# Cross attention of a decoder block on one Trainium2 core: a third pair of weight buffers and a reordered TensorE step

## The chip, the cores and the metric

The kernel runs as one program on one core of a Trainium2 chip. The metric is the device time of one execution in microseconds (us); three executions of the kernel before gave 686.88, 688.14 and 689.22, median 688.14.

## The reference

One pre-norm decoder block on x of shape (4, 512, 128): self attention with 16 heads of 64, cross attention with 16 heads of 8 on a context of 154 tokens, and a gated feed-forward part. Each adds its result to x. What matters here is the cross attention, whose softmax runs over the heads (axis 1), not over the keys:

```python
Qh, Kh, Vh = (split_heads(Q), split_heads(K), split_heads(V))
energy = jnp.einsum('bhqd,bhkd->bhqk', Qh, Kh) * scale
attn = jax.nn.softmax(energy, axis=1)
out = jnp.einsum('bhqk,bhkd->bhqd', attn, Vh)
out = out.transpose(0, 2, 1, 3).reshape(b, -1, D_MODEL)
return out @ Wo_w.T + Wo_b
```

For one query and one key, 16 energies (one a head) are normalised against each other.

## The kernel before, in words

Every engine has its own instruction list, written out in the order in which it runs; semaphores named in the code (`x_exp2`, `x_low`, ...) tie the engines together, and a wait stops all that is queued behind it on its engine. The self attention fills the span up to about 375 us, norms and queries follow to about 440 us, then comes the cross attention (about 440 to 600 us) and then the gates and the feed-forward part.

The cross attention works in **units** of 64 queries for all 16 heads, a tile of 128 keys x 1024 (16 heads x 64) in two of the eight PSUM banks. Three such slots (`slot_of`, L267, banks 0 to 5) are used in turn, bank 6 takes the weighted products, bank 7 the projections. There are 40 units: 8 "left" ones (`UL`, L257; units 0 to 7) hold the last 26 keys of all four batches side by side, 32 (`UM`) hold the first 128 keys of one batch. Two main units make a tile of 128 queries. A unit w goes through these operations:

1. TensorE `energies(w)` (L1310): 16 matmuls (64 small ones for a left unit). It waits for `x_exp2`, that is for the second exponential of unit w-3, which used the same slot.
2. VectorE `max_heads(w)` (L875): maximum over the heads (tile `xm`).
3. TensorE `shift_max(w)` (L1329): two matmuls add minus the maximum in PSUM.
4. ScalarE `exp_first(w)` (L615): exponentials into `xe`.
5. VectorE `sum_heads(w)` (L884): sum over the heads (`xsum`).
6. ScalarE `log_sum(w)` (L623): two logarithms, first `xlog_hi` in 16 bits (L629), then `xlog` in 32 bits (L630). Each counts `x_log` up by one.
7. GpSimd L426: `xlog_lo` = `xlog` - `xlog_hi`, counts `x_lo`.
8. TensorE `shift_log(w)` (L1338): four matmuls subtract both parts of the logarithm in PSUM.
9. ScalarE `exp_second(w)` (L632): the softmax weights, in 32 bits. Their upper 16 bits are read in place as bfloat16.
10. GpSimd L433: the low part of the weights, in two halves of 8 heads, each counts `x_low`.
11. TensorE `weighted(., 0)` and `weighted(., 1)` (L1350): 16 matmuls each. For a tile of two units there are four such calls, spread over two steps: heads 0 to 7 in one step, 8 to 15 in the next.
12. VectorE `out_tile` (L906): sums high and low parts into `xo`, counts `x_out`. The next tile's products wait for it.

The lists are software-pipelined. Step w of each engine holds (extras left out):

```python
# TensorE, L1399
energies(w); weighted(w, 0); shift_log(w - 2); weighted(w, 1)   # then extras, shift_max(w)
# VectorE, L914
max_heads(w); sum_heads(w - 1)                                  # out_tile and extras come first
# ScalarE, L648
exp_first(w - 1); exp_second(w - 2); log_sum(w - 1)             # extras come first
# GpSimd, L421
# xlog_lo of w, then both halves of the low part of w - 1
```

`weighted` in step w works on tile n and half `part` with n, part = divmod(w - UL - 4, 2). In a step with part 0 it waits for the first GpSimd half of the tile's second unit, which is unit w-3, and for `x_out`. In a step with part 1 it waits for that unit's second half (now unit w-4).

The **extras** belong to a batch that is complete (`since` counts steps from the first one, eight steps a batch): TensorE `turn_tiles` (step 0), `out_proj_3` (1), `centre_3` (2), `variance_3` (3), `expert_scores` (5), each before `shift_max`; ScalarE `turned_out` (1), `squares_3` (3: L445 and L446), `logs_3` and `scale_3` (4: L450 and L454), each before `exp_first`; VectorE `resid_3` (2), `norm_3` (5, L899), `keep_scores` (6).

The weights of main tiles lie in two buffer pairs (`xa0`/`xal0`, `xa1`/`xal1`, L170 to L176), used in turn (`weights_of`, L261). The exponential of tile n waits for the products of tile n-2 (`x_pv`, L638).

All matmuls have the line of the helper, L1062, in the profile; the tiles tell them apart.

The second exponentials of units 0, 10, 18 and 38 start at 449.19, 481.77, 513.92 and 592.10 us: these times cut the stage into the stretches used below.

Of the kernel before, what the change touches and what calls it, by code (L numbers as in the profile page):

```python
# [19 lines left out]
F32 = mybir.dt.float32  # L20
F16 = mybir.dt.float16
# [5 lines left out]
B, T, D = 4, 512, 128  # L27
H, DH = 16, 64
PAIRS = H // 2
# [5 lines left out]
XH, XD = 16, 8  # L35
# [18 lines left out]
def decoder(nc, x, ctx_main, ctx_left, wq, wk, wv, wo, bias_qkv, b_o, xwq, xwk, xwv, xwo, xbqk, xbo, xbv,  # L54
            proj, c12, win1, wout1, win2, wout2, bins, consts, out):
    with ExitStack() as stack:
        def sb(name, shape, dt):
            return stack.enter_context(nc.sbuf_tensor(name, shape, dt))
# [12 lines left out]
        ones_row = cst[:, 384:512]  # L71
        xT = sb("xT", [128, B * T], F32)
        biases = sb("biases", [128, 3, PAIRS], F32)
        w_split = sb("w_split", [128, 2 * 3 * H * DH], F16)
        w_hi = w_split[:, 0:3 * H * DH].rearrange("p (a n) -> p a n", a=3)
        w_lo = w_split[:, 3 * H * DH:].rearrange("p (a n) -> p a n", a=3)

        xn3 = w_split[:, 0:2 * B * T].bitcast(F32).rearrange("p (b t) -> p b t", b=B)
        wo_hi = sb("wo_hi", [128, PAIRS, D], F16)
        wo_lo = sb("wo_lo", [128, PAIRS, D], F16)  # L80
        bo = sb("bo", [128, 1], F32)
        xw = sb("xw", [128, 2, 128], F32)
        xw_q = sb("xw_q", [128, XG, XR], F32)
# [20 lines left out]
        xn_hi = sb("xn_hi", [128, B, T], F16)  # L104
# [63 lines left out]
        xlog_hi, xlog_lo = sb("xlog_hi", [128, 2, 64], F16), sb("xlog_lo", [128, 2, 64], F16)  # L168
        xscore = sb("xscore", [128, TT, E], F32)
        xa0 = sb("xa0", [128, XH, 128], F32)  # L170
        xal0 = xn_lo[:, :, :].rearrange("p b t -> p (b t)").rearrange("p (h q) -> p h q", h=XH)
        free1 = XH * T + XH * T // 2
        xa1 = r1[:, free1:free1 + XH * 128].rearrange("p (h t) -> p h t", h=XH)
        free1 = 2 * (free1 + XH * 128)
        xal1 = r1h[:, free1:free1 + XH * 128].rearrange("p (h t) -> p h t", h=XH)
        xa, xa_lo = [xa0[:, :, :], xa1], [xal0, xal1]  # L176
        xa_hi = [a.bitcast(BF16).rearrange("p h (t two) -> p h t two", two=2)[:, :, :, 1] for a in xa]
        xo = sb("xo", [128, KT, 128], F32)
        xoT = sb("xoT", [128, T], F32)
# [77 lines left out]
        UL, UM = T // 64, B * T // 64  # L257
        UNITS = UL + UM
        TILES = UM // 2

        def weights_of(w):  # L261
            if w < UL:
                return left, left_hi, left_lo, slice(64 * w, 64 * w + 64)
            n = (w - UL) // 2
            return xa[n % 2], xa_hi[n % 2], xa_lo[n % 2], slice(64 * (w % 2), 64 * (w % 2) + 64)

        def slot_of(w):  # L267
            return ps[:, 2 * (w % 3):2 * (w % 3) + 2, :]
# [172 lines left out]
        def _(act):  # L441
# [190 lines left out]
            def exp_second(w):  # L632
                if not 0 <= w < UNITS:
                    return
                act.wait_ge(x_shift2, w + 1)
                n = (w - UL) // 2
                if n >= 2:
                    act.wait_ge(x_pv, n - 1)  # L638
                a, hi, lo, cols = weights_of(w)
                act.activation(a[:, :, cols], slot_of(w).rearrange("p a (h q) -> p (a h) q", q=64), ACT.Exp).then_inc(x_exp2, 1)  # L640

# [3 lines left out]
                    act.wait_ge(x_proj, b)  # L645
                act.activation(xoT[:, :], ps[:, 7, :], ACT.Copy).then_inc(x_T, 1)

            for w in range(UNITS + 2):  # L648
                since = w - 2 * UL - 4
                if since >= 0:  # L650
                    b = since // 8
                    if since % 8 == 1:
                        turned_out(b)
                    if since % 8 == 3:
                        squares_3(b)
                    if since % 8 == 4:
                        logs_3(b)
                        scale_3(b)
                exp_first(w - 1)
                exp_second(w - 2)  # L660
                log_sum(w - 1)
# [77 lines left out]
        def _(dve):  # L739
# [171 lines left out]
                dve.tensor_reduce(xo[:, n % KT, :].rearrange("p (h d) -> p h d", h=XH), o.rearrange("p h two d -> p h d two"),  # L911
                                  AX_X, ALU.add).then_inc(x_out, 1)

            for w in range(UNITS + 3):  # L914
                n, since = w - UL - 6, w - 2 * UL - 4
                if n >= 0 and n % 2 == 0:
                    out_tile(n // 2)
                if since >= 0:
                    if since % 8 == 2:
                        resid_3(since // 8)  # L920
                    if since % 8 == 5:
                        norm_3(since // 8)
                    if since % 8 == 6:
                        keep_scores(since // 8)
                max_heads(w)
                sum_heads(w - 1)
# [133 lines left out]
        def _(pe):  # L1060
# [277 lines left out]
            def shift_log(w):  # L1338
                if not 0 <= w < UNITS:
                    return  # L1340
                pe.wait_ge(x_exp, w + 1)
                pe.wait_ge(x_lo, w + 1)
                for half in range(2):
                    o = slot_of(w)[:, half, :].rearrange("p (h q) -> p h q", q=64)
                    for part in (xlog_hi, xlog_lo):
                        last = mm(o, minus_ident16[:, :], part[:, w % 2, :].unsqueeze(1).broadcast_to([128, 8, 64]),
                                  False, part is xlog_lo)
                last.then_inc(x_shift2, 1)

            def weighted(w, quarter):  # L1350

                n, part = divmod(w - UL - 4, 2)
                if not 0 <= n < TILES:
                    return
                b, q = divmod(n, KT)
                if quarter == 0:
                    pe.wait_ge(x_low, 2 * (UL + 2 * n + 1) + part + 1)
                    if n:
                        pe.wait_ge(x_out, n)
                s, cols = n % 2, slice(128 * q, 128 * q + 128)  # L1360
                first = part * XH // 2 + quarter * XH // 4
                for h in range(first, first + XH // 4):
                    base = 256 * (n % 2) + 2 * XD * h
                    both, high = ps[:, 6, base:base + 2 * XD], ps[:, 6, base:base + XD]
                    mm(both, xa_hi[s][:, h, :], xv[:, b, h, :, :], h == 0, False)
                    mm(high, xa_lo[s][:, h, :], xv[:, b, h, 0, :], False, False)
                    mm(both, left_hi[:, h, cols], xvl[:, b, h, :, :], False, False)
                    last = mm(high, left_lo[:, h, cols], xvl[:, b, h, 0, :], False, True)
                if part and quarter:
                    last.then_inc(x_pv, 1)  # L1370
# [25 lines left out]
                              proj_sb[:, :], True, True)  # L1396
                last.then_inc(scored, 1)

            for w in range(UNITS + 4):  # L1399
                energies(w)  # L1400
                weighted(w, 0)
                shift_log(w - 2)
                weighted(w, 1)
                since = w - 2 * UL - 4
                if since >= 0:
                    b = since // 8
                    if since % 8 == 0:
                        turn_tiles(b)
                    if since % 8 == 1:
                        out_proj_3(b)  # L1410
                    if since % 8 == 2:
                        centre_3(b)
                    if since % 8 == 3:
                        variance_3(b)
                    if since % 8 == 5:
                        expert_scores(b)
                shift_max(w)
# [135 lines left out]
```

## Time and profile before

| | before |
|---|---|
| median of 3 executions | 688.14 us |
| the profiled execution, its own time | 687.01 us |
| span of the profiled execution | 685.2 us |
| mean granted TensorE clock (1 is 2.4 GHz) | 0.936 |
| TensorE matmul busy | 593.9 us, 87% |
| VectorE busy | 447.2 us, 65% |
| ScalarE busy | 370.4 us, 54% |
| GpSimd busy | 368.7 us, 54% |

The span is what the trace covers; the execution's own time is 1.8 us longer. Busy time of TensorE counts overlapping, pipelined matmuls, so it is not a measure of how full the engine is; in a row, the distance from one start to the next tells more than the duration. A timeline row has: start (us from the span's start), duration, engine, line, operation, output and inputs, shapes, count, and in brackets the idle time of the engine before it and what ended it. PE is TensorE, DVE VectorE, ACT ScalarE, POOL GpSimd.

### The profile page before, as it was taken

How to read it: one execution, taken by the hardware profiler on the slowest of the kernel's cores; microseconds unless marked ns; L12 is line 12 of the kernel's file. 1: busy time of each engine (PE TensorE's matmuls, PEld its weight loads, DVE VectorE, ACT ScalarE, POOL GpSimd, SP SyncE). 2: the span in 40 equal slices, each digit the busy share in tenths (PEclk: the TensorE clock that was granted, in tenths of full speed). 3: DMA queues.
4: the chain of work that ended last, by engine and by line, in shares of the span. 5: the costliest groups of instructions: out<-in, count | busy, mean ns of one | idle time of the engine just before them, and what ended most of it. 6: DMA issues, size and time to landing. Idle time of an engine off the chain costs nothing.

```text
span 685.2 us, 17242 instructions
## 1 busy us (share of the span) xinstructions
PE 593.9 (87%) x7236; PEld 334.7 (49%) x7236; DVE 447.2 (65%) x701; ACT 370.4 (54%) x570; POOL 368.7 (54%) x295
## 2 busy tenths in 40 slices
PE   4779999999999999999999999686879888754795
PEld 1235556566656666565665543233445555521231
DVE  2637777587877878787787155777666677474432
ACT  2636666565556655566655414367557676524540
POOL 1587788587676676766767800057565566600000
PEclk9989999999999999999999999889899999955599
DMA  8522322323233232332323000000000000000001
GB/s 256 131 47 48 79 64 57 84 49 94 57 86 81 62 91 56 89 74 67 91 51 94 1 1 0 2 3 2 1 3 1 2 2 3 2 0 0 1 15 46
DMA packets 33311, 32.43 MB, mean 47 GB/s; under 512 B 5361, under 2 KB 31186, under 8 KB 33234
## 3 DMA queue, kind: packets, MB, share of 16 engines
q1 hardware_dynamic: 33234, 31.33, 18.5%
q8 instruction: 57, 0.93, 0.6%
q14 instruction: 20, 0.16, 0.1%
HBM read 5.04 MB, written 1.05 MB: 9 GB/s over the span
## 4 chain that ended last, share of the span: by engine, by line
PE 55%; POOL 15%; DVE 14%; issue 10%; ACT 3%; DMA 1%; POOLq 0%; SPq 0%; DVEq 0%; ACTq 0%
PE ps L1062 52%; POOL r L433 7%; DVE m_q L810 6%; POOL xn_lo L433 5%; PE ps L1215 2%; POOL xlog_lo L426 2%; DVE xe L765 1%; DVE parts L765 1%; POOL r L396 1%; POOL k_stack L363 1%; DVE r L1020 1%; DMA biases<-in_bias_qkv 1%; DVE r L852 1%; ACT r L713 0%; PE ps L1169 0%
## 5 line engine op out<-in xcount | busy, mean ns | idle before, releaser
L396 POOL TENSOR_TENSOR r<-r 128x1024 f16<-128x1024 f32 x128 | 239.7, 1895 | 92.0 <-ACT r L534 92.0
L810 DVE TENSOR_REDUCE m_q<-ps 128x2 f32<-128x1024 f32 x128 | 156.3, 1221 | 68.6 <-PE ps L1062 68.6
L1062 PE MATMUL ps<-r 96*128 96x64 f16 (+3 forms) x1536 | 158.1, 261 | 9.3 <-ACT r L640 4.7
L534 ACT ACTIVATE r<-ps 128x1024 f32<-128x1024 f32 x128 | 126.3, 1011 | 51.5 <-PE ps L1062 51.3
L1062 PEld LDWEIGHTS ps<-r 96*128 96x128 f16 (+3 forms) x1536 | 71.3, 100 | 78.9 <-ACT r L640 12.9
L1062 PE MATMUL ps<-v_hi,r 128*128 128x65 f16 x2048 | 105.1, 194 | 4.5 <-POOL r L396 4.5
L1062 PEld LDWEIGHTS ps<-v_hi,r 128*128 128x128 bf16 (+1 forms) x2048 | 99.0, 98 | 12.2 <-issue 6.8
L1062 PE MATMUL ps<-v_lo,r 128*128 128x64 f16 x1024 | 100.9, 193 | 0.0
L1062 PEld LDWEIGHTS ps<-v_lo,r 128*128 128x128 bf16 x1024 | 94.2, 99 | 0.2
L881 DVE TENSOR_REDUCE xm<-ps 128x64 bf16<-128x1024 f32 x40 | 49.0, 1225 | 46.7 <-PE ps L1062 46.3
L426 POOL TENSOR_TENSOR xlog_lo<-xlog,xlog_hi 128x64 f16<-128x64 f32 x40 | 12.3, 307 | 110.8 <-ACT xlog L630 110.8
L890 DVE TENSOR_REDUCE xsum<-xe 128x64 f32<-128x1024 f32 x40 | 48.4, 1210 | 2.8 <-ACT xe L621 2.7
L433 POOL TENSOR_TENSOR r<-r 128x512 f16<-128x512 f32 x48 | 48.9, 1041 | 0.3 <-ACT r L640 0.3
L1062 PE MATMUL ps<-xn_hi,w_split 128*128 128x512 f16 x128 | 39.3, 389 | 6.4 <-DVE xn_lo L753 3.4
L621 ACT ACTIVATE xe<-ps 128x1024 f32<-128x1024 f32 x40 | 40.6, 1014 | 5.0 <-PE ps L1062 5.0
L640 ACT ACTIVATE r<-ps 128x1024 f32<-128x1024 f32 x24 | 24.6, 1024 | 26.7 <-PE ps L1062 26.7
L1062 PE MATMUL ps<-xlog_hi,minus_ident 128*128 128x512 f16 x80 | 32.3, 404 | 3.6 <-POOL xlog_lo L426 3.1
L433 POOL TENSOR_TENSOR xn_lo<-xa 128x512 f16<-128x512 f32 x32 | 32.6, 1042 | 0.0
L1062 PE MATMUL ps<-xlog_lo,minus_ident 128*128 128x512 f16 x80 | 32.4, 405 | 0.0
L550 ACT ACTIVATE r<-ps,biases 128x512 f16<-128x512 f32 x32 | 21.8, 682 | 18.6 <-PE ps L1215 18.6
L1062 PE MATMUL ps<-xvl,r 128*128 128x16 f16 (+1 forms) x512 | 31.5, 168 | 0.0
L1062 PE MATMUL ps<-xm,minus_ident 128*128 128x512 bf16 x80 | 26.3, 414 | 3.9 <-DVE xm L881 3.9
(192 smaller groups left out, 1006.9 us busy)
## 6 DMA issues: line engine op xcount, KB each, us to landing
r<-parts SPq DMA_DIRECT2D x96, 128.0 KB, 2.5
r<-xe SPq DMA_DIRECT2D x96, 128.0 KB, 2.5
xT<-in_x SPq DMA_DIRECT2D x4, 256.0 KB, 6.1
r<-m_row SPq DMA_DIRECT2D x64, 1.0 KB
out_T<-xT SPq DMA_DIRECT2D x4, 256.0 KB
r<-in_wo SPq DMA_DIRECT2D x1, 512.0 KB, 7.8
r<-in_wq SPq DMA_DIRECT2D x1, 384.0 KB, 4.2
r<-in_wk SPq DMA_DIRECT2D x1, 384.0 KB, 4.6
```

Source lines behind the costliest of these rows:

```text
L396: pool.tensor_tensor(prob_lo[:, h, tiles, :], prob[:, h, tiles, :], prob_hi[:, h, tiles, :], ALU.subtract).then_inc(lo_pool, 1)
L426: pool.tensor_tensor(xlog_lo[:, w % 2, :], xlog[:, w % 2, :], xlog_hi[:, w % 2, :], ALU.subtract).then_inc(x_lo, 1)
L433: pool.tensor_tensor(lo[:, heads, cols], a[:, heads, cols], hi[:, heads, cols], ALU.subtract).then_inc(x_low, 1)
L534: act.activation(prob[:, h, 2 * half:2 * half + 2, :], st[half], ACT.Exp, scale=DH ** -0.5).then_inc(exp_done[half], 1)
L550: act.activation(oT_hi[:, n, :], bank_o, ACT.Identity, bias=biases[:, 2, n % PAIRS:n % PAIRS + 1]).then_inc(oT_hi_done, 1)
L621: act.activation(xe[:, w % 2, :, :], slot_of(w).rearrange("p a (h q) -> p q (a h)", q=64), ACT.Exp).then_inc(x_exp, 1)
L640: act.activation(a[:, :, cols], slot_of(w).rearrange("p a (h q) -> p (a h) q", q=64), ACT.Exp).then_inc(x_exp2, 1)
L765: dve.scalar_tensor_tensor(parts[slot][:, 2, :], bank_p, biases[:, 0, n % PAIRS:n % PAIRS + 1], parts[slot][:, 0, :], ALU.add, ALU.subtrac ...
L810: dve.tensor_reduce(m_q[:, slot, :, q], ps[:, 5:7, :], AX_X, ALU.max).then_inc(max_done, 1)
L881: dve.tensor_reduce(xm[:, w % 2, :], slot_of(w).rearrange("p a (h q) -> p q (a h)", q=64), AX_X, ALU.max).then_inc(x_max, 1)
L890: dve.tensor_reduce(xsum[:, w % 2, :], xe[:, w % 2, :, :], AX_X, ALU.add).then_inc(x_sum, 1)
L1062: return pe.matmul(o, lhsT, rhs, start=start, stop=stop, skip_group_check=True)
```

## The change

Four edits, all in the cross attention. (1) A third pair of weight buffers, `xa2` and `xal2`: `xa2` lies in `w_split`, which is made larger by what `wo_hi` and `wo_lo` took and now holds these two as well; `xal2` lies in `xn_hi`, which is no longer read by then. `exp_second` of tile n waits for the products of tile n-3. (2) The weighted products, `out_tile` and all extras come one step later, so the loops have one more step. (3) In a TensorE step, `shift_log(w - 2)` stands ahead of `weighted(w, 0)`. (4) In `shift_log` the two matmuls with `xlog_hi` come first and wait only for the first logarithm; the two with `xlog_lo` follow and wait for GpSimd.

```diff
--- before.py
+++ after.py
@@ -71,13 +71,13 @@
         ones_row = cst[:, 384:512]
         xT = sb("xT", [128, B * T], F32)
         biases = sb("biases", [128, 3, PAIRS], F32)
-        w_split = sb("w_split", [128, 2 * 3 * H * DH], F16)
+        w_split = sb("w_split", [128, 2 * 3 * H * DH + 2 * PAIRS * D], F16)
         w_hi = w_split[:, 0:3 * H * DH].rearrange("p (a n) -> p a n", a=3)
-        w_lo = w_split[:, 3 * H * DH:].rearrange("p (a n) -> p a n", a=3)
+        w_lo = w_split[:, 3 * H * DH:2 * 3 * H * DH].rearrange("p (a n) -> p a n", a=3)
+        wo_hi, wo_lo = (w_split[:, n:n + PAIRS * D].rearrange("p (a n) -> p a n", a=PAIRS)
+                        for n in (2 * 3 * H * DH, 2 * 3 * H * DH + PAIRS * D))
 
         xn3 = w_split[:, 0:2 * B * T].bitcast(F32).rearrange("p (b t) -> p b t", b=B)
-        wo_hi = sb("wo_hi", [128, PAIRS, D], F16)
-        wo_lo = sb("wo_lo", [128, PAIRS, D], F16)
         bo = sb("bo", [128, 1], F32)
         xw = sb("xw", [128, 2, 128], F32)
         xw_q = sb("xw_q", [128, XG, XR], F32)
@@ -173,7 +173,9 @@
         xa1 = r1[:, free1:free1 + XH * 128].rearrange("p (h t) -> p h t", h=XH)
         free1 = 2 * (free1 + XH * 128)
         xal1 = r1h[:, free1:free1 + XH * 128].rearrange("p (h t) -> p h t", h=XH)
-        xa, xa_lo = [xa0[:, :, :], xa1], [xal0, xal1]
+        xa2 = w_split[:, 2 * B * T:2 * B * T + 2 * XH * 128].bitcast(F32).rearrange("p (h t) -> p h t", h=XH)
+        xal2 = xn_hi[:, :, :].rearrange("p b t -> p (b t)").rearrange("p (h q) -> p h q", h=XH)
+        xa, xa_lo = [xa0[:, :, :], xa1, xa2], [xal0, xal1, xal2]
         xa_hi = [a.bitcast(BF16).rearrange("p h (t two) -> p h t two", two=2)[:, :, :, 1] for a in xa]
         xo = sb("xo", [128, KT, 128], F32)
         xoT = sb("xoT", [128, T], F32)
@@ -262,7 +264,7 @@
             if w < UL:
                 return left, left_hi, left_lo, slice(64 * w, 64 * w + 64)
             n = (w - UL) // 2
-            return xa[n % 2], xa_hi[n % 2], xa_lo[n % 2], slice(64 * (w % 2), 64 * (w % 2) + 64)
+            return xa[n % 3], xa_hi[n % 3], xa_lo[n % 3], slice(64 * (w % 2), 64 * (w % 2) + 64)
 
         def slot_of(w):
             return ps[:, 2 * (w % 3):2 * (w % 3) + 2, :]
@@ -634,8 +636,8 @@
                     return
                 act.wait_ge(x_shift2, w + 1)
                 n = (w - UL) // 2
-                if n >= 2:
-                    act.wait_ge(x_pv, n - 1)
+                if n >= 3:
+                    act.wait_ge(x_pv, n - 2)
                 a, hi, lo, cols = weights_of(w)
                 act.activation(a[:, :, cols], slot_of(w).rearrange("p a (h q) -> p (a h) q", q=64), ACT.Exp).then_inc(x_exp2, 1)
 
@@ -645,8 +647,8 @@
                     act.wait_ge(x_proj, b)
                 act.activation(xoT[:, :], ps[:, 7, :], ACT.Copy).then_inc(x_T, 1)
 
-            for w in range(UNITS + 2):
-                since = w - 2 * UL - 4
+            for w in range(UNITS + 3):
+                since = w - 2 * UL - 5
                 if since >= 0:
                     b = since // 8
                     if since % 8 == 1:
@@ -911,8 +913,8 @@
                 dve.tensor_reduce(xo[:, n % KT, :].rearrange("p (h d) -> p h d", h=XH), o.rearrange("p h two d -> p h d two"),
                                   AX_X, ALU.add).then_inc(x_out, 1)
 
-            for w in range(UNITS + 3):
-                n, since = w - UL - 6, w - 2 * UL - 4
+            for w in range(UNITS + 4):
+                n, since = w - UL - 7, w - 2 * UL - 5
                 if n >= 0 and n % 2 == 0:
                     out_tile(n // 2)
                 if since >= 0:
@@ -1339,17 +1341,17 @@
                 if not 0 <= w < UNITS:
                     return
                 pe.wait_ge(x_exp, w + 1)
-                pe.wait_ge(x_lo, w + 1)
-                for half in range(2):
-                    o = slot_of(w)[:, half, :].rearrange("p (h q) -> p h q", q=64)
-                    for part in (xlog_hi, xlog_lo):
+                for part, ready, count in ((xlog_hi, x_log, 2 * w + 1), (xlog_lo, x_lo, w + 1)):
+                    pe.wait_ge(ready, count)
+                    for half in range(2):
+                        o = slot_of(w)[:, half, :].rearrange("p (h q) -> p h q", q=64)
                         last = mm(o, minus_ident16[:, :], part[:, w % 2, :].unsqueeze(1).broadcast_to([128, 8, 64]),
                                   False, part is xlog_lo)
                 last.then_inc(x_shift2, 1)
 
             def weighted(w, quarter):
 
-                n, part = divmod(w - UL - 4, 2)
+                n, part = divmod(w - UL - 5, 2)
                 if not 0 <= n < TILES:
                     return
                 b, q = divmod(n, KT)
@@ -1357,7 +1359,7 @@
                     pe.wait_ge(x_low, 2 * (UL + 2 * n + 1) + part + 1)
                     if n:
                         pe.wait_ge(x_out, n)
-                s, cols = n % 2, slice(128 * q, 128 * q + 128)
+                s, cols = n % 3, slice(128 * q, 128 * q + 128)
                 first = part * XH // 2 + quarter * XH // 4
                 for h in range(first, first + XH // 4):
                     base = 256 * (n % 2) + 2 * XD * h
@@ -1396,12 +1398,12 @@
                               proj_sb[:, :], True, True)
                 last.then_inc(scored, 1)
 
-            for w in range(UNITS + 4):
+            for w in range(UNITS + 5):
                 energies(w)
+                shift_log(w - 2)
                 weighted(w, 0)
-                shift_log(w - 2)
                 weighted(w, 1)
-                since = w - 2 * UL - 4
+                since = w - 2 * UL - 5
                 if since >= 0:
                     b = since // 8
                     if since % 8 == 0:
```

## Rows read from the trace of the kernel before

**Rows 1.** The chain that ended last, between 508 and 592 us, by line

```profile
by line: issue 39.5%; POOL xn_lo L433 27.3%; POOL r L433 23.8%; POOL xlog_lo L426 7.7%; PE ps L1062 1.7%; POOLq L425 0.4%
```

**Rows 2.** Stretches: length, then PE, PEld, DVE, ACT, POOL busy; granted clock; DMA; GB/s

```profile
449.19:481.77 32.58, 23.31 (x484) 10.81 (x483) 23.86 (x21) 22.82 (x41) 23.03 (x30) 0.97 0.01 3
481.77:513.92 32.15, 25.72 (x438) 15.54 (x435) 20.22 (x20) 18.22 (x32) 18.43 (x24) 0.88 0.01 2
513.92:592.10 78.18, 67.76 (x1116) 44.15 (x1114) 52.40 (x56) 54.84 (x96) 46.06 (x60) 0.96 0.01 2
```

**Rows 3.** Timeline, two steps of the main part: energies, products, shifts, exponentials, GpSimd

```profile
562.83 0.64 PE L1062 MATMUL ps<-r 96*128 96x64 f16 x16 [0.28 <-ACT r L640]
...
563.30 0.18 PE L1062 MATMUL ps<-xv,xa 128*128 128x16 f16 x1
...
565.87 0.59 PE L1062 MATMUL ps<-xm,minus_ident 128*128 128x512 bf16 x2
...
566.30 0.63 PE L1062 MATMUL ps<-r 96*128 96x64 f16 x16
...
566.63 2.04 POOL L433 TENSOR_TENSOR r<-r 128x512 f16<-128x512 f32 x2
566.97 1.22 DVE L881 TENSOR_REDUCE xm<-ps 128x64 bf16<-128x1024 f32 x1 [0.66 <-PE ps L1062]
567.73 0.21 PE L1062 MATMUL ps<-xv,r 128*128 128x16 f16 x2 [0.80 <-POOL r L433]
...
568.15 0.38 PE L1062 MATMUL ps<-xlog_hi,minus_ident 128*128 128x512 f16 x1
...
569.01 0.19 PE L1062 MATMUL ps<-xv,r 128*128 128x16 f16 x2
...
569.21 1.02 ACT L640 ACTIVATE xa<-ps 128x1024 f32<-128x1024 f32 x1 [1.68 <-PE ps L1062]
...
570.86 2.04 POOL L433 TENSOR_TENSOR xn_lo<-xa 128x512 f16<-128x512 f32 x2
```

**Rows 4.** Timeline, left units: one unit's chain from its energies to two steps later

```profile
456.82 0.69 PE L1062 MATMUL ps<-r 96*32 96x64 f16 x64 [0.68 <-ACT r L640]
...
457.58 1.22 DVE L881 TENSOR_REDUCE xm<-ps 128x64 bf16<-128x1024 f32 x1 [1.00 <-PE ps L1062]
...
458.72 1.21 DVE L890 TENSOR_REDUCE xsum<-xe 128x64 f32<-128x1024 f32 x1
...
459.96 0.26 ACT L629 ACTIVATE xlog_hi<-xsum 128x64 f16<-128x64 f32 x1 [0.30 <-DVE xsum L890]
...
460.90 0.38 PE L1062 MATMUL ps<-xlog_hi,minus_ident 128*128 128x512 f16 x1 [0.49 <-POOL xlog_lo L426]
...
463.03 0.69 PE L1062 MATMUL ps<-r 96*32 96x64 f16 x64 [0.66 <-ACT r L640]
```

**Rows 5.** Timeline, extras: variance, shift and first exponential after it; scores; transposes

```profile
526.16 1.10 PE L1062 MATMUL ps<-ln_sq,cst 128*128 128x512 f32 x2
...
527.10 0.59 PE L1062 MATMUL ps<-xm,minus_ident 128*128 128x512 bf16 x2
...
528.62 1.01 ACT L621 ACTIVATE xe<-ps 128x1024 f32<-128x1024 f32 x1
...
564.98 1.04 PE L1062 MATMUL ps<-proj_sb,w_split 128*128 128x16 f32 x8
...
576.87 0.63 PE L1377 MATMUL ps<-cst,xo 128*128 128x128 f32 x4
```

**Rows 6.** Busy time and granted clock in two slices of 2 us

```profile
510.00:512.00 2.00, 0.64 (x17) 0.53 (x17) 1.66 (x4) 1.38 (x4) 1.36 (x3) 1.00 0.00 0
...
538.00:540.00 2.00, 2.00 (x25) 0.96 (x24) 0.00 (x0) 1.31 (x4) 0.00 (x0) 0.50 0.00 0
```

**Rows 7.** Timeline, a shift at the low clock: its first matmul and what follows it

```profile
536.79 0.59 PE L1062 MATMUL ps<-xlog_hi,minus_ident 128*128 128x512 f16 x1
...
538.45 0.24 PE L1062 MATMUL ps<-xv,r 128*128 128x16 f16 x2
```

## The prediction

> **What bounds the kernel now.** I read the chain that ended last first, for the main part of the cross attention. Half of it is GpSimd's low part (L433: 27.3% and 23.8%), 7.7% the low part of the logarithm, and 39.5% "issue", which is TensorE, ScalarE and VectorE between two such pieces [rows 1]. GpSimd is therefore a link of a loop, though it is busy only 46.06 of 78.18 us [rows 2]. A full engine is not the reason: no engine's work fills the stretch.
>
> The timeline shows the loop [rows 3]. GpSimd starts the low part of a unit at 566.63. TensorE, which was idle for 0.80 us, starts the weighted products at 567.73, when the first half is there. The log shift stands behind these products (568.15), the second exponential starts 1.06 later (569.21), and 1.65 after that GpSimd starts the next low part (570.86): 4.23 us for this unit. In a step that holds the tile's other half the low part has long been there (energies at 562.83, products at once at 563.30), and the time from one low part to the next is 3.23 to 3.7. The stage confirms it: 8 units without extras took 32.15 us, 20 units with extras 78.18, 4.02 and 3.91 a unit, part of it at the low clock [rows 2].
>
> Before products exist, another loop binds [rows 4]: energies 456.82, maximum +0.76, sum +1.14, logarithm +1.24, shift +0.94 (TensorE waited 0.49 for GpSimd's low part), next but one energies +2.13. That is 6.21 for two units, 3.10 a unit, against 3.26 measured over the first ten with a cold start [rows 2].
>
> **The change part by part.** All durations are of the profiled execution (687.01 us; its span 685.2 and 1.8 outside). The median is 688.14, 1.1 more.
>
> *Third buffers.* They add and remove no instruction. They only let the products come one unit later without holding up the exponential. The new homes are free by then: the output weights have been used, and the normed input too. Cost 0.
>
> *Products one unit later.* A step with part 0 now needs a low part that is one whole unit older. That removes the 0.80 wait [rows 3]. GpSimd has 2.04 + 0.31 us of work a unit, so at 2.9 us a unit it still keeps up; it stops being a link. What is late next is the softmax chain itself, and then TensorE's own work.
>
> *Shift ahead of the products.* It moves 0.42 us (567.73 to 568.15) behind the shift. The products are now queued behind the shift's wait for the logarithm, and shift_max behind them.
>
> *Halves apart.* The shift's four matmuls take 0.86 [rows 3]. Where TensorE waits for GpSimd's part, two of them (0.43) can now be issued in that wait, since the high part is ready 0.6 us earlier. In the left part this shortens the two-unit loop from 6.21 to 5.78.
>
> *The new loop of the main part*, from rows 3 and 4: energies to maximum 0.67, to sum 1.14, to logarithm 1.24, to the shift's low half 0.94, then 0.43 + 0.20 to the second exponential (1.06 less the half already done), then 1.07 to the energies two steps later: 5.69, so 2.85 a unit. Through TensorE alone, a step is 0.47 (562.83 to 563.30) + 0.86 + 0.84 for the products (twice 567.73 to 568.15) + 0.43 for shift_max (565.87 to 566.30) = 2.60. So without extras the chain binds, not TensorE. An `out_tile` in front of a maximum may cost 0.2 in each pair: I take 5.9.
>
> *Extras.* Before, TensorE's wait for GpSimd hid much of them. Now they stand on the path. A variance takes 0.94 (526.16 to 527.10) and I take the same for the projection and the centring; the scores 0.89 (564.98 to 565.87, the latter in rows 3); the transposes at most 0.63 [rows 5]. Pair by pair of the eight steps: transposes and projection, 5.20 + 1.57 = 6.8; centring and variance, 5.20 + 1.88 = 7.1; logs and scores: ScalarE's two instructions push the first exponential to 1.52 after shift_max (527.10 to 528.62), the second exponential queues behind it (+1.0) and the energies come 1.07 later, 3.6 against 3.0 for TensorE alone, and the sum, logarithm and shift of that unit follow late too, together 6.9; the last pair 5.7. With 0.7 for `out_tile` that is 27.2 for eight units.
>
> *Clock.* At full clock a shift takes 0.86, at the low level (granted 0.50, that is 1.2 of 2.4 GHz) 1.66 (536.79 to 538.45) [rows 6, 7]. The mean clock was 0.88 in the eight-unit stretch and 0.96 in the last [rows 2]; TensorE was busy 0.64 of the 2 us from 510 on, and a low stretch began at about 513 [rows 6]. A low stretch costs some 0.8 in a shift alone. I leave 1.5 us of this in the eight units and 1.0 in the rest; the bounds are none and some 3.5 in all.
>
> *Ends.* One more step at the end puts two product calls and the last batch-2 extras a step later, while GpSimd works on the last low part (2.04); before, TensorE waited there. Between -0.5 and +0.8, I take +0.3.
>
> **The sum.** Units 0 to 10: 5 pairs x 0.43 = 2.1, less a start at the low clock, so -1.8. Units 10 to 18: 32.15 becomes 4 x 5.9 + 1.5 = 25.1, so -7.1. Units 18 to 38: 78.18 becomes 2 x 27.2 + 14.2 for the first four steps of a batch + 1.0 = 69.6, so -8.6. Ends +0.3. Together -17.2: 669.8 against 687.0, or 670.9 against the median. The rest of the kernel is untouched.
>
> The Trainium skill (TensorE: Matmul & The Clock Gate, Part 1) says that a throttled clock is the default and that activity releases it. By that rule a TensorE with fewer waits should not fall at all in this stage; that is a rival below. The trace agrees in so far as the low stretch after 510 us follows a wait [rows 6]; but some waits stay, the one for the logarithm above all, so I keep a good half of the loss.
>
> **The rivals.**
>
> *The clock stays up.* Nothing is left of the 2.5 us of low clock, and `out_tile` hides: units 10 to 18 take 22.8 (-9.3), units 18 to 38 take 2 x 26.5 + 13.9 = 66.9 (-11.3). With -1.8 and +0.3 that is -22.2: 664.8, or 665.9 by the median. For it: the removed waits. Against it: every hidden 0.1 to 0.2 us must go too.
>
> *The wait moves to the logarithm.* The products no longer fill the time in which `xlog_lo` comes, and if splitting the shift gives nothing (the high half issues no earlier than the low one), everything behind it is late: 0.67 + 1.14 + 1.24 + 0.94 + 0.86 + 0.84 + 0.43 = 6.1 a pair, with all 4.3 us of extras on top: 28.7 for eight units. Units 0 to 10: 0. Units 10 to 18: 24.4 + 1.5, -6.2. Units 18 to 38: 57.4 + 15.6 + 1.0 = 74.0, -4.2. Ends +0.3. Together -10.1: 676.9, by the median 678.0. For it: in the left part TensorE waits 0.49 for exactly this [rows 4], and the extras add to this loop. Against it: the high logarithm is 0.6 us earlier.
>
> *The wait for the buffer of results.* `weighted` also waits for `x_out`, the previous tile's `out_tile` on VectorE. If that came late in the shorter steps, products would wait up to 0.4 every second unit, 14 times, 5.6 us: some 676. Against it: it has the energies and the shift (1.33 us) to run in, and VectorE is busy only 52.40 of 78.18 [rows 2].
>
> *Slower: the clock stays low.* Place: the main part, TensorE in order. At 1.2 GHz a step is about 0.64 + 1.66 + 0.96 + 0.86 = 4.1, with extras about doubled 5.1 a unit, against 3.94 now. (0.64 is the full length of the energies' row; 0.96 and 0.86 are estimates from the ratio of rows 7 to rows 3, less for short matmuls.) At the full clock I expect 3.2 to 3.3. The change loses when more than 0.4 of the stage is at the low level; at half it gives 28 x 4.2 = 118 against 110, 695. Against it: the means now are 0.88 and 0.96, less than a quarter and a tenth at the low level, with more waits than later [rows 2, 6].
>
> *It does nothing.* That would need the 0.80 wait to stand beside an equal one. Only the energies' wait for the slot (0.28 in rows 3) is near, and it is much shorter.
>
> **How the numbers follow.** Forecast 0.57, wait moves to the logarithm 0.20, clock stays up 0.14, `x_out` 0.04, low clock 0.03, nothing 0.02. The predicted time is the forecast's, 670.9. The range holds the forecast with its bounds (666 to 676), reaches down to the rival with the clock up and up to the moved wait: 663.5 to 680. Faster and slower count beyond 0.3%, 2.1 us, about what a measurement of this kernel can tell from no change: faster 0.57 + 0.20 + 0.14 + 0.04 = 0.95, same 0.02, slower 0.03.
>
> **What would show it.** In the profile after, GpSimd L433 should be gone from the chain, and no products should wait for it except at the very end. The weighted products should start right behind the low half of the shift. TensorE should wait before `xlog_lo` matmuls in some steps and before `xlog_hi` ones rarely. Second exponentials should come in pairs of 5.7 to 5.9 us where there are no extras, and 8 units of a batch in 27.2. The left units should run at 2.9. The forecast is wrong if the pairs without extras take over 6.1 (the logarithm binds), if the products wait for VectorE, if a batch takes 29 or more (extras cost more than their own time), or if the granted clock of the stage falls below 0.8. A gain outside 440 to 600 us would be unexplained by all of this.

## The result, and the profile after

The changed kernel takes 662.07 us (median of 4 executions, 659.66 to 664.41) against 687.51 for the kernel before, measured again beside it: ratio 0.9645, interval 0.9617 to 0.9673. The forecast was 670.9 with a range of 663.5 to 680, so the direction was right and the gain of 25 us was half as large again as the 17 expected, just outside the range. The profiled execution took 662.91 us, with a span of 661.1.

The same three stretches as [rows 2], between the second exponentials of units 0, 10, 18 and 38, and behind them the part after the last `out_tile`. The columns are length, busy time of PE, PEld, DVE, ACT and POOL, granted clock, DMA share and GB/s.

```profile
448.36:477.07 28.71, 23.65 (x460) 9.32 (x458) 22.73 (x20) 23.25 (x40) 21.73 (x29) 0.96 0.01 3
477.07:499.58 22.51, 21.94 (x408) 13.54 (x409) 19.80 (x20) 18.70 (x32) 18.43 (x25) 1.00 0.01 2
499.58:564.80 65.22, 63.87 (x1139) 42.62 (x1136) 53.14 (x57) 53.28 (x93) 46.77 (x62) 1.00 0.01 3
572.58:661.10 88.52, 56.62 (x122) 20.41 (x122) 39.15 (x158) 31.75 (x53) 0.21 (x1) 0.65 0.03 12
```

| stretch | before | forecast | after |
|---|---|---|---|
| start to unit 0 | 449.19 | 449.2 | 448.36 |
| units 0 to 10 | 32.58 | 30.8 | 28.71 |
| units 10 to 18 | 32.15 | 25.1 | 22.51 |
| units 18 to 38 | 78.18 | 69.6 | 65.22 |
| unit 38 to the last `out_tile` | 7.15 | 7.5 | 7.78 |
| behind it | 85.95 | 86.0 | 88.52 |

All of the gain lies in the cross attention, and each of its three stretches beat its forecast. Busy times of VectorE, ScalarE and GpSimd in the stretches hardly moved; the idle time between them went. The granted clock was 1.00 in the last two stretches, where it was 0.88 and 0.96.

Next a step of the main part without extras, in the timeline of the kernel after. It answers to [rows 3].

```profile
483.78 0.64 PE L1064 MATMUL ps<-r 96*128 96x64 f16 x16
483.93 0.41 DVE L913 TENSOR_REDUCE xo<-ps 128x128 f32<-128x256 f32 x1
484.04 0.26 ACT L631 ACTIVATE xlog_hi<-xsum 128x64 f16<-128x64 f32 x1 [0.32 <-DVE xsum L892]
...
484.44 0.59 PE L1064 MATMUL ps<-xlog_hi,minus_ident 128*128 128x512 f16 x2
484.46 1.23 DVE L883 TENSOR_REDUCE xm<-ps 128x64 bf16<-128x1024 f32 x1
484.52 0.31 POOL L428 TENSOR_TENSOR xlog_lo<-xlog,xlog_hi 128x64 f16<-128x64 f32 x1 [0.52 <-ACT xlog L632]
...
484.88 0.61 PE L1064 MATMUL ps<-xlog_lo,minus_ident 128*128 128x512 f16 x2
485.53 1.02 ACT L642 ACTIVATE w_split<-ps 128x1024 f32<-128x1024 f32 x1 [0.17 <-PE ps L1064]
485.60 1.21 DVE L892 TENSOR_REDUCE xsum<-xe 128x64 f32<-128x1024 f32 x1
486.14 0.59 PE L1064 MATMUL ps<-xm,minus_ident 128*128 128x512 bf16 x2
486.61 0.64 PE L1064 MATMUL ps<-r 96*128 96x64 f16 x16
486.84 0.26 ACT L631 ACTIVATE xlog_hi<-xsum 128x64 f16<-128x64 f32 x1 [0.29 <-DVE xsum L892]
...
487.69 0.60 PE L1064 MATMUL ps<-xlog_lo,minus_ident 128*128 128x512 f16 x2
488.33 1.02 ACT L642 ACTIVATE xa<-ps 128x1024 f32<-128x1024 f32 x1 [0.17 <-PE ps L1064]
```

Read it as the forecast's chain: energies 483.78, maximum +0.68 (484.46), sum +1.14, logarithm +1.24 (486.84), low half of the shift +0.85, second exponential +0.64 (488.33). The high half is issued while GpSimd still makes the low part, and the low half starts 0.05 after that part is done (484.52 + 0.31 = 484.83). The exponential writes `w_split`, the third buffer. `out_tile` (483.93) runs in time that VectorE had free, though not much is left there: VectorE is busy 19.80 of the 22.51 us. The two steps around it take 2.80 and 2.83 us: 5.63 a pair, forecast 5.69 without `out_tile` and 5.9 with it.

The chain that ended last, between 453 and 500 us:

```profile
by line: PE ps L1064 39.5%; issue 24.6%; DVE xsum L892 23.4%; ACT r L642 6.6%; ACT xlog L632 4.2%; ACT xa L642 2.2%; DVE xm L883 0.7%; ACT xlog_hi L631 0.4%; DVEq L882 0.2%; ACTq L640 0.1%
```

GpSimd, half of the chain in [rows 1], is gone from it. The waits between 452 and 565 us show what is late next. Each row says who waited for whom, then the total in us, how often, and the longest; PEld is TensorE's weight load, which comes ahead of its matmul.

```profile
DVE xm L883 <- PE ps L1064: 15.4, 27, 1.2
ACT xlog_hi L631 <- DVE xsum L892: 12.8, 35, 0.5
PEld ps L1064 <- POOL xlog_lo L428: 8.9, 27, 0.3
PEld ps L1064 <- ACT r L642: 8.1, 13, 0.9
```

ScalarE waits for the sum 35 times, and TensorE for the low part of the logarithm 27 times, at most 0.3 us. Its longer waits, up to 0.9, are for a second exponential to free the slot. There is none for the weights' low part.

### The profile page after: what moved, and what is told of

It reads as the page before. It is cut to its first block, busy times and chain, and to the rows that moved or that the text cites. A ratio compares the mean times of both kernels' runs of the same rounds, so it can differ in the third digit from the quotient of the medians.

```text
span 661.1 us, 17240 instructions
## 1 busy us (share of the span) xinstructions
PE 590.2 (89%) x7236; PEld 330.9 (50%) x7236; DVE 447.5 (68%) x701; ACT 371.0 (56%) x570; POOL 369.2 (56%) x295
## 4 chain that ended last, share of the span: by engine, by line
PE 66%; DVE 19%; ACT 6%; issue 5%; POOL 3%; DMA 1%; POOLq 0%; SPq 0%; DVEq 0%; ACTq 0%
PE ps L1064 63%; DVE m_q L812 6%; DVE xsum L892 4%; PE ps L1217 2%; DVE xe L767 2%; DVE parts L767 1%; POOL r L398 1%; POOL k_stack L365 1%; ACT r L642 1%; ACT xe L623 1%; DVE r L1022 1%; DMA biases<-in_bias_qkv 1%; DVE r L854 1%; ACT xlog L632 1%; ACT r L715 1%
## 5 line engine op out<-in xcount | busy, mean ns | idle before, releaser
L536 ACT ACTIVATE r<-ps 128x1024 f32<-128x1024 f32 x128 | 126.3, 1011 | 51.4 <-PE ps L1064 51.2
L435 POOL TENSOR_TENSOR r<-r 128x512 f16<-128x512 f32 x36 | 36.7, 1040 | 0.0
L1064 PE MATMUL ps<-xm,minus_ident 128*128 128x512 bf16 x80 | 24.8, 392 | 5.5 <-DVE xm L883 5.5
L790 DVE RECIPROCAL rsum<-ps 128x4 f32<-128x4 f32 x64 | 11.4, 178 | 25.7 <-PE ps L1064 22.2
L518 ACT ACTIVATE parts<-ps,biases 128x512 f16<-128x512 f32 x16 | 11.0, 688 | 31.7 <-PE ps L1064 31.7
L1064 PE MATMUL ps<-xvl,r 128*128 128x16 f16 (+1 forms) x512 | 28.7, 168 | 0.0
L518 ACT ACTIVATE xe<-ps,biases 128x512 f16<-128x512 f32 x16 | 11.0, 688 | 31.5 <-PE ps L1064 31.5
L794 DVE TENSOR_TENSOR o_n<-ps,rsum 128x256 f32<-128x256 f32 x64 | 27.2, 424 | 2.2
```

The lines of the kernel that those rows point to most:

```text
L435: pool.tensor_tensor(lo[:, heads, cols], a[:, heads, cols], hi[:, heads, cols], ALU.subtract).then_inc(x_low, 1)
L518: act.activation(parts[slot][:, 1, :], bank_p, ACT.Identity, bias=biases[:, 1, n % PAIRS:n % PAIRS + 1]).then_inc(k_hi, 1)
L536: act.activation(prob[:, h, 2 * half:2 * half + 2, :], st[half], ACT.Exp, scale=DH ** -0.5).then_inc(exp_done[half], 1)
L794: dve.tensor_tensor(o_n[:, :, h, :], o_view[:, :, 0:DH], rsum[:, h, :].unsqueeze(2).broadcast_to([128, KT, DH]), ALU.mult).then_inc(o_done, 1)
L1064: return pe.matmul(o, lhsT, rhs, start=start, stop=stop, skip_group_check=True)
```

## The experiments

Twelve runs beside the kernel before and the changed one. The stretches in each are cut by the second-exponential times of its own trace. Each ratio is to the kernel before measured beside that run (medians 685.87 to 687.51), with its interval; b_later, b_order, b_halves and a_no_halves have the same one, 686.50.

| kernel | median us | ratio to before | 0 to 10 | 10 to 18 | 18 to 38 |
|---|---|---|---|---|---|
| before | 687.51 | 1 | 32.58 | 32.15 | 78.18 |
| after | 662.07 | 0.9645 (0.9617 to 0.9673) | 28.71 | 22.51 | 65.22 |
| b_later | 666.69 | 0.9708 (0.9667 to 0.9749) | 31.14 | 24.54 | 66.42 |
| b_order | 670.60 | 0.9763 (0.9719 to 0.9806) | 31.26 | 24.56 | 69.28 |
| b_halves | 687.08 | 1.0000 (0.9978 to 1.0022) | 31.23 | 31.98 | 78.25 |
| b_order_halves | 665.88 | 0.9694 (0.9653 to 0.9735) | 28.81 | 24.56 | 67.94 |
| a_no_halves | 670.41 | 0.9755 (0.9715 to 0.9794) | 31.13 | 24.53 | 68.44 |
| a_no_order | 663.14 | 0.9665 (0.9640 to 0.9691) | 28.71 | 24.21 | 65.32 |
| a_two_pairs | 665.66 | 0.9706 (0.9684 to 0.9729) | 28.72 | 25.89 | 67.28 |
| b_filler | 682.59 | 0.9944 (0.9922 to 0.9966) | 32.51 | 29.86 | 77.10 |
| a_half_products | 660.06, one run | | 28.67 | 22.50 | 63.50 |
| a_same | 661.43 | 0.9638 (0.9600 to 0.9675) | 28.70 | 22.50 | 65.08 |
| a_warm_tail | 657.70 | 0.9580 (0.9546 to 0.9613) | 28.78 | 22.51 | 65.21 |
| a_warm_tail2 | 655.75 | 0.9544 (0.9522 to 0.9566) | 28.67 | 22.50 | 65.10 |

**One part at a time.** b_later has the third buffers and the later products alone:

```diff
-                for part, ready, count in ((xlog_hi, x_log, 2 * w + 1), (xlog_lo, x_lo, w + 1)):
+                pe.wait_ge(x_lo, w + 1)
...
-                shift_log(w - 2)
                 weighted(w, 0)
+                shift_log(w - 2)
                 weighted(w, 1)
```

> The kernel before with the third buffers and the products one unit later; step order and undivided shift as before. Theory A (the GpSimd wait was the whole matter; TensorE then waits in no product): almost all of the gain, pairs of units without extras in 6.1 to 6.2 us against 7.46, no low clock between 455 and 565 us, 668 us in all. Theory B (the order and the halves carry as much as the lateness): under half the gain, 675 us or more, pairs of 6.6 us or more.

Measured 666.7, pairs of 6.13 to 6.14, granted clock 1.00: theory A. The lateness with its buffers is worth 20 us when it comes without the other two parts (686.5 beside it).

b_order has the other order alone:

```diff
                 energies(w)
-                weighted(w, 0)
                 shift_log(w - 2)
+                weighted(w, 0)
                 weighted(w, 1)
```

> The kernel before with the shift ahead of the products, nothing else. The products still wait for GpSimd. Theory A: the shift no longer stands behind the GpSimd wait, so the second exponential does not hang on it, but the wait holds up shift_max: a gain of 4 to 10 us (677 to 683), pairs of about 6.5. Theory B, that the lateness is needed for any gain: within 2 us of the kernel before.

Measured 670.6, a good deal more than either theory had: units 10 to 18 take 24.56, the same as with the lateness. The shift had always been ready; it only stood behind products that waited. Put ahead, it fills the very time in which GpSimd makes the half that the products need. Timeline of b_order:

```profile
493.62 2.04 POOL L433 TENSOR_TENSOR r<-r 128x512 f16<-128x512 f32 x2
...
493.81 0.38 PE L1062 MATMUL ps<-xlog_hi,minus_ident 128*128 128x512 f16 x1
...
494.46 0.38 PE L1062 MATMUL ps<-xlog_lo,minus_ident 128*128 128x512 f16 x1
494.67 0.17 PE L1062 MATMUL ps<-xv,xa 128*128 128x16 f16 x1
```

The first half of the low part is there at about 493.62 + 1.04 = 494.66 (each half takes 1.04), the shift is issued by 494.67, and the products hardly wait.

b_halves has the divided shift alone:

```diff
-                pe.wait_ge(x_lo, w + 1)
-                for half in range(2):
-                    o = slot_of(w)[:, half, :].rearrange("p (h q) -> p h q", q=64)
-                    for part in (xlog_hi, xlog_lo):
+                for part, ready, count in ((xlog_hi, x_log, 2 * w + 1), (xlog_lo, x_lo, w + 1)):
+                    pe.wait_ge(ready, count)
+                    for half in range(2):
+                        o = slot_of(w)[:, half, :].rearrange("p (h q) -> p h q", q=64)
```

> The kernel before with the shift's halves waited for apart, nothing else. Both theories: the left units gain 0.4 us a pair (5.7 against 6.2), some 1.5 to 2 us, and the main units nothing, since there the shift stands behind the GpSimd wait and finds the logarithm ready: 685 to 686 us.

Alone it gives nothing that can be measured in the whole time; the 685 to 686 expected was missed. The trace does show the left units' pairs at 5.7 instead of 6.2; 32.58 becomes 31.23. In the main part the shift stood behind the GpSimd wait and found everything ready.

b_order_halves combines those two, with the products in their old place and two buffer pairs:

> The kernel before with the order and the halves, but with products in their old place and two buffer pairs. If the lateness only matters through the GpSimd wait, and the order already hides that wait, units 10 to 18 take 22.5 to 23.5 us and the whole 664 to 667. If the shorter steps bring the GpSimd wait back (the first half of the low part is ready 1.1 us behind the second exponential, and the products now come 1.3 us behind the energies), units 10 to 18 take 24 us or more and the whole 668 or more.

The second outcome for the stretch: 24.56. The whole came out at 665.9, which lies in the first outcome's 664 to 667, so neither holds in both. Its timeline has the GpSimd wait back in every second step:

```profile
495.51 2.04 POOL L433 TENSOR_TENSOR r<-r 128x512 f16<-128x512 f32 x2
495.61 0.61 PE L1062 MATMUL ps<-xlog_lo,minus_ident 128*128 128x512 f16 x2
...
496.61 0.20 PE L1062 MATMUL ps<-xv,r 128*128 128x16 f16 x2 [0.39 <-POOL r L433]
```

So the parts are not additive. Order or lateness alone takes units 10 to 18 from 32.15 to 24.5; the divided shift takes a further 2 us only if both are there: 24.56 with the order alone, 24.21 with the lateness alone (a_no_order, below), 22.51 with both.

**One part undone.** a_no_halves is the changed kernel with the shift undivided:

> The changed kernel with the shift undivided again. If the chain through the logarithm binds pairs (5.63 us now), they go back by up to 0.43 to 6.05, units 0 to 38 lose 14 pairs x 0.3 to 0.43 without extras and less with them: 666 to 669 us. If TensorE's own work binds, pairs stay at 5.7 and the time within 1 us of the changed kernel.

670.4, above the expected 666 to 669. Units 10 to 18 go from 22.51 to 24.53, 0.5 a pair, above the 0.3 to 0.43 expected; units 0 to 10 lose 2.4. Units 18 to 38 lose 3.2, which is 0.32 a pair, less than where there are no extras, as expected. The chain through the logarithm binds.

a_no_order puts `weighted(w, 0)` ahead of the shift again:

> The changed kernel with the first product call ahead of the shift again. It waits for nothing, but it delays the shift by 0.42 us unless the shift would wait for the logarithm anyway. If the shift's low half waits for GpSimd in every step (as the trace of the changed kernel has it, high half at +0.40 and low half at +0.84 after the logarithm), the product call fills that wait and the loss is 0.1 to 0.3 a unit at most: 663 to 668 us. If the shift's start binds, 0.42 a unit: 675 us.

663.1, 1.1 above the changed kernel, which is not clear of the noise. In the traces units 10 to 18 lose 1.7, which is 0.21 a unit, and units 18 to 38 nothing (65.32 against 65.22). The product call fills most of the wait for the logarithm. Without the halves the order is even a loss: b_later, which has the old order, takes 66.42 in units 18 to 38 and a_no_halves, which has the new one, 68.44. There the whole shift waits for the logarithm's low part and the products stand behind it, which is the forecast's moved wait: in one such step TensorE stands idle for 0.61 us (a_no_halves, at 525.73), where in b_later the products fill the time and 0.22 is left (at 526.42). In units 10 to 18 the two kernels are equal (24.53 and 24.54).

a_two_pairs takes the third pair away from the changed kernel:

```diff
-            return xa[n % 3], xa_hi[n % 3], xa_lo[n % 3], slice(64 * (w % 2), 64 * (w % 2) + 64)
+            return xa[n % 2], xa_hi[n % 2], xa_lo[n % 2], slice(64 * (w % 2), 64 * (w % 2) + 64)
...
-                if n >= 3:
-                    act.wait_ge(x_pv, n - 2)
+                if n >= 2:
+                    act.wait_ge(x_pv, n - 1)
```

> The changed kernel with two pairs of weight buffers as before. The exponential of a tile then waits for products that TensorE starts behind the shift in the same step: about 0.8 us later for every second unit. I expect 0.4 to 0.8 a pair, 668 to 674 us. If the third pair is not needed, within 1 us of the changed kernel.

665.7, below the 668 to 674 expected, though units 10 to 18 take 25.89, that is 0.85 a pair more, and units 18 to 38 2.1 more. Together that is 5.4 us; the medians differ by 3.6, and the part behind the last `out_tile` was 2.4 shorter in this trace (86.12) than in that of the kernel after. Lateness needs the third pair to pay: b_order_halves, without any lateness, is as fast (665.9).

**What the chain is made of.** a_half_products leaves out the products of the weights' low parts:

```diff
-                    mm(high, xa_lo[s][:, h, :], xv[:, b, h, 0, :], False, False)
-                    mm(both, left_hi[:, h, cols], xvl[:, b, h, :, :], False, False)
-                    last = mm(high, left_lo[:, h, cols], xvl[:, b, h, 0, :], False, True)
+                    last = mm(both, left_hi[:, h, cols], xvl[:, b, h, :, :], False, True)
```

> The changed kernel without the products of the low parts of the weights (xa_lo, left_lo): 16 instead of 32 small matmuls a step, 0.4 us of TensorE less in each; the output lacks that part. If the chain through the logarithm binds, pairs without extras stay at 5.6 us and only the steps with extras gain, 2 to 5 us in all. If TensorE's work binds, every unit gains 0.4, 11 us.

Its stretches, to be set against those of the kernel after:

```profile
478.83:501.33 22.50, 20.16 (x296) 10.94 (x297) 19.79 (x21) 18.69 (x32) 18.40 (x25) 1.00 0.01 1
501.33:564.83 63.50, 58.31 (x803) 33.87 (x801) 52.80 (x57) 52.74 (x93) 46.70 (x62) 1.00 0.01 2
```

22.50 against 22.51 with 296 matmuls instead of 408: the softmax chain binds there, not TensorE. With extras, 63.50 against 65.22: some of the extra steps are TensorE's. The time of the whole, 660.06, is that of one execution; the argument rests on the stretches of its trace.

**The price of the low clock.** b_filler is the kernel before with idle matmuls in steps 12 to 19:

```diff
                 energies(w)
+                if UL + 4 <= w < 2 * UL + 4:
+                    filler(4 if w % 2 == 0 else 1, 7)
                 weighted(w, 0)
```

> The kernel before with idle matmuls into bank 7 behind the energies of steps 12 to 19 (4 of 512 columns where the products wait for GpSimd, 1 elsewhere), results unused. It prices the low clock of units 10 to 18, 32.15 us before. If the low clock cost 2.3 us there, the stretch takes 29.8 (4 pairs of 7.46) at granted clock 1.00 from 482 us to about 508; if it is the wait alone, 32 us or more.

```profile
479.15:509.01 29.86, 26.09 (x454) 15.56 (x451) 20.13 (x20) 17.82 (x32) 18.40 (x24) 1.00 0.01 2
```

29.86 against 32.15, as expected: the low clock cost 2.3 us in this stretch, and it came from TensorE's waits, since filling them kept the clock at 1.00. The fillers cost nothing themselves: 29.86 is four pairs of 7.46, and the kernel before has the same pair where its clock stays up (4.44 + 3.02, from 494.12 to 501.58). The GpSimd wait itself cost the other 5.3 down to 24.54.

**The feed-forward part.** It took 88.52 us in the trace after and 85.95 before.

> The changed kernel once more. In its first trace the time behind the last out_tile was 88.5 us, in eight other traces of its relatives and of the kernel before 85.6 to 87.0, with more low clock late in the feed-forward part. If that was chance of the clock, this trace has 85.6 to 87 there and a span of about 659; if the change itself costs there, 88.5 again and 661.

The second trace of the changed kernel has 87.29, between the two outcomes, with a span of 657.8; b_halves had 87.02 and b_order_halves 87.10. In the twelve traces without idle matmuls there the part takes 85.59 (b_later) to 88.52, though its instructions are the same in all. So it varies by up to 3 us from trace to trace without any change in it. In both traces of the changed kernel, clock 0.65 and 0.66, the clock had fallen again twice or more for a few microseconds late in the part. The seven kernels with late products take 86.6 there on average and the five others 86.4: a cost of the lateness does not show. Whether the changed kernel itself costs 1 or 2 us there, two traces cannot tell; that stays open.

That part runs at half clock for 50 us, so I tried the fillers there: 4 to 16 matmuls of 512 columns ahead of each wait, into free banks.

```diff
             turn_tiles(B - 1)
+            filler(5, 3)
             out_proj_3(B - 1)
+            filler(14, 3)
             centre_3(B - 1)
+            filler(5, 3)
             variance_3(B - 1)
+            filler(9, 3)
             expert_scores(B - 1)
+            filler(16, 3)
...
                 if b + 1 < B:
+                    filler((16, 6, 4)[b], 3 if b == 0 else 7)
                     gates_in(b + 1)
...
+                if b == B:
+                    filler(7, 0)
...
+            filler(7, 0)
             result(B - 1)
```

> The changed kernel with idle matmuls (512 columns, results unused) in TensorE's waits from the last weighted products on, into banks that are free. If waits set the clock, it stays at 1.00 where it was 0.50 (572 to 624 us), the float32 matmuls there take half (2.08 becomes 1.1), and the part behind the last out_tile gets 5 to 10 us shorter. If the clock falls for another reason, or the fillers hold up what they stand before, 0 to 5 us longer.

657.7, 3.7 below a_same beside it, and 81.67 behind the last `out_tile`. A low stretch was left from 602 us on, behind a wait of 2.7. The second version fills that one:

> The kernel with idle matmuls behind the cross attention again, with 27 instead of 16 ahead of the second gates transposes and 18 instead of 16 ahead of the first. In the first one TensorE still waited 2.7 us there and the clock was low from 602 to 613 us. If that wait set it, it stays up there and the part behind the last out_tile takes 80 us or less (81.7 before), 655 to 657 in all. If the fillers already hold up what follows, 82 or more.

655.75, interval of the ratio 0.9522 to 0.9566: the lowest median of all, clearly below the changed kernel, though its interval overlaps that of a_warm_tail. The part took 80.69, a little over the 80 expected. Its row, and TensorE's timeline in it:

```profile
574.51:655.20 80.69, 66.77 (x224) 27.28 (x224) 39.13 (x158) 31.49 (x53) 0.20 (x1) 0.92 0.04 14
```

```profile
579.17 3.19 PE L1064 MATMUL ps<-minus_ident 128*128 128x512 bf16 x14
582.98 1.13 PE L1064 MATMUL ps<-xT,cst 128*128 128x512 f32 x2 [0.62 <-DVE xT L897]
...
595.60 1.02 PE L1064 MATMUL ps<-w_split,win_sb 128*128 128x512 f32 x2
...
596.67 5.99 PE L1064 MATMUL ps<-minus_ident 128*128 128x512 bf16 x27
603.02 0.64 PE L1442 MATMUL ps<-cst,r 128*96 128x128 f32 x4 [0.35 <-DVE r L1028]
```

In the kernel after, the centring and the product with `win_sb` are these rows:

```profile
581.05 2.07 PE L1064 MATMUL ps<-xT,cst 128*128 128x512 f32 x2 [3.42 <-DVE xT L897]
...
596.90 1.91 PE L1064 MATMUL ps<-w_split,win_sb 128*128 128x512 f32 x2
```

A little over half the duration at twice the clock (1.2 and 2.4 GHz).

## Why the forecast was right in kind and too small

**The bound of before** was read rightly: GpSimd's low part as a link of the loop, TensorE idle 0.80 behind it. b_later and b_order each take it off the way to the second exponential, by different edits, and units 10 to 18 fall to 24.5 in both. The forecast gave this gain to the lateness alone and none to the order; b_order shows that either is enough in the plain steps.

**The new loop** was right. Its price of 5.69 measured 5.63: the way from the logarithm to the low half is 0.85, not the 0.94 of [rows 4]. a_half_products shows that the chain, not TensorE, binds.

**Halves apart**, 0.43 a pair, measured 0.5 (24.53 less 22.51, over four pairs).

The step that failed is the sum. Four of its terms left too little gain:

- *Units 0 to 10, -1.8*: measured -3.9. The forecast took only the divided shift there. But the stretch ends with unit 10, whose second exponential already stands behind the first products that wait for GpSimd: that one interval was 4.56 us before, 3.24 in b_order and b_later, 2.79 after. 1.3 of the missing 2.1 is this, a wait that I had placed in the next stretch. The rest is the halves' higher price (0.5 for 0.43 in five pairs) and the 0.3 taken off for the low clock at the start, which did not show: the first pair went from 6.55 to 6.04, like the others.
- *Clock, 1.5 and 1.0 us left*: nothing was left, the clock was 1.00 throughout. b_filler prices what the first stretch had at 2.3. Before, TensorE's matmuls waited for GpSimd 14 times from 482 to 592 us, up to 1.2 us each time; after, they waited six times in all from 477 to 565 us, the longest wait 0.4. b_later and b_order, with single waits up to 0.7, stayed at 1.00 as well. The Trainium skill (TensorE: Matmul & The Clock Gate, Part 1) says that activity releases the throttle. The traces agree with it here, 1.00 after and in b_filler; I had given that rival 0.14.
- *`out_tile`, 0.2 in each pair*: hidden wholly where there are no extras, 0.8 us in the first stretch; another 1.7 stood for it in the second, where no run separates it from the extras.
- *Extras*: eight units took 26.07 (512.66 to 538.73, second exponentials of units 22 and 30) against 26.5 without `out_tile`. That the sum came so near is partly luck: pair by pair from unit 19 on, the measured 6.56, 7.55, 6.34 and 5.62 stand against 6.8, 7.1, 6.9 and 5.7. The first four steps of a batch took 13.08 against 13.9, and this is again a boundary: the stretch from unit 18 to unit 22 starts with an interval without extras (2.83) and ends before the one with the variance and ScalarE's logarithm instructions (3.86). From unit 19 to unit 23 it is 14.11.

The three stretches together came out 9.1 us below the forecast; the start, the end and the feed-forward part (+2.6) gave back 2. The largest shares are the clock and `out_tile`, 2.5 each, and the first stretch, 2.1.

**The rivals.** "The clock stays up" came nearest: it had 22.8 and 66.9 where 22.51 and 65.22 were measured, and its 664.8 stands against 662.91 for the profiled execution. What it missed is the same first term and the same boundary. The moved wait is real, but only without the divided shift, in a_no_halves. `x_out` never held the products up. The third buffers, "cost 0", add no work, but without them 3.6 us of the median are lost (a_two_pairs; 5.4 in the stretches).

## What to carry to other kernels

An operation that is ready should not stand behind one that waits for another engine: moving it ahead (b_order) gained as much in the plain steps as making the waiting one late with a third buffer (24.56 and 24.54), and a buffer costs memory while an order costs none. In the stretch with extras the lateness was 2.9 us better (66.42 against 69.28). Try the parts of such a change alone, since here two of them did the same work and the third gave nothing until one of them was in. When a forecast cuts a stage into stretches, ask of each stretch which waits and which extras its first and last intervals contain, and add the low clock of the old waits to what their removal gives.

## What was not expected of the hardware

Idle matmuls in the waits of a part with little work (80 us behind the cross attention) raised the mean granted clock there from 0.65 to 0.92, though the matmuls themselves are useless. The part became 5.6 to 7.8 us shorter by the traces (81.67 and 80.69 against 87.29 and 88.52); the median of a_warm_tail is 3.7 below that of a_same beside it. Two float32 matmuls of 512 columns took 2.07 us at the low level and 1.13 at the full one. Without the idle matmuls the length of that part varied by 3 us between traces with the same instructions there, which is more than half of the spread between executions of the changed kernel (659.66 to 664.41).
